# Cross attention: one head per row half of the PE array, score and exp tiles issued in pairs on opposite halves, value bias folded into the output bias

**Profiler page.** The page is one execution under the profiler, slowest core; times in us unless marked ns, Lnnn a source line. Parts: engine busy times, 40 slices in busy tenths (PEclk is TensorE's granted clock), DMA queues, the critical chain, the costliest instruction groups (busy, mean ns, idle before and its releaser), DMA issues. The chain is left out here.

```text
span 1482.6 us, 22540 instructions
## 1 busy us (share of the span) xinstructions
PE 1231.7 (83%) x5988; PEld 741.0 (50%) x5989; DVE 848.0 (57%) x1840; ACT 639.3 (43%) x1307; POOL 306.6 (21%) x564
## 2 busy tenths in 40 slices
PE   4899999999999999736998998888954784999980
PEld 2444545454454544313454554445433663888870
DVE  4778777777777776124444344434117763666665
ACT  2266565656565665411333333343412342444430
POOL 1001010101010100050312202200002783444440
PEclk9699999999999999967999999999966897999995
DMA  4223232333333222043225414532229884333329
GB/s 114 59 44 80 58 80 59 79 66 79 69 78 79 57 57 54 26 133 86 59 84 144 134 63 118 157 84 74 93 70 293 277 282 123 98 103 96 97 85 340
DMA packets 123142, 156.82 MB, mean 106 GB/s; under 512 B 17872, under 2 KB 95440, under 8 KB 123088
## 3 DMA queue, kind: packets, MB, share of 16 engines
q1 hardware_dynamic: 114256, 133.94, 33.8%
q0 software_dynamic: 6528, 17.90, 3.2%
q10 hardware_dynamic: 2304, 4.33, 0.8%
HBM read 70.33 MB, written 45.30 MB: 78 GB/s over the span
## 5 line engine op out<-in xcount | busy, mean ns | idle before, releaser
L489 DVE TENSOR_REDUCE xa_row_max<-xa_ps_s 128x1 f32<-128x512 f32 x512 | 329.5, 685 | 139.9 <-PE xa_ps_s L600 138.8
L386 ACT ACTIVATE xa_probs<-xa_ps_t 128x512 f32<-128x512 f32 x512 | 285.1, 596 | 182.9 <-PE xa_ps_t L611 181.7
L600 PE MATMUL xa_ps_s<-xa_k_slab,xa_q_slab 96*128 96x512 f32 x512 | 247.6, 490 | 15.6 <-DVE xa_row_max L489 7.9
L611 PE MATMUL xa_ps_t<-xa_q_slab,xa_k_slab 100*128 100x512 f32 x512 | 210.6, 415 | 3.3 <-ACT xa_probs L386 3.3
L600 PEld LDWEIGHTS xa_ps_s<-xa_k_slab,xa_q_slab 96*128 96x128 f32 x512 | 99.9, 196 | 178.5 <-DVE xa_row_max L489 151.1
L623 PE MATMUL xa_ps_o<-xa_probs,xa_v_aug 128*32 128x512 f32 x1024 | 136.4, 605 | 1.1 <-ACT xa_probs L386 0.9
L1083 ACT ACTIVATE sa_probs<-sa_ps_t 128x512 f32<-128x512 f32 x128 | 74.2, 594 | 131.3 <-PE sa_ps_t L1291 131.1
L1166 DVE TENSOR_REDUCE sa_row_max<-sa_ps_s 128x1 f32<-128x512 f32 x128 | 83.4, 685 | 64.7 <-PE sa_ps_s L1281 63.9
L611 PEld LDWEIGHTS xa_ps_t<-xa_q_slab,xa_k_slab 100*128 100x128 f32 x512 | 97.3, 191 | 27.7 <-ACT xa_probs L386 15.2
L309 POOL TENSOR_TENSOR xa_tick<-xa_tick 128x1 f32<-128x1 f32 x40 | 7.7, 192 | 450.7 <-PE xa_ps_o L623 371.7
L963 POOL TENSOR_TENSOR sa_tick<-sa_tick 128x1 f32<-128x1 f32 x80 | 15.6, 200 | 376.4 <-ACT sa_squares L1047 256.0
(11 more groups left out here) (222 smaller groups left out, 2271.3 us busy)
## 6 DMA issues: line engine op xcount, KB each, us to landing
mo_x_rows<-rows_x_scratch SPq DMA_DIRECT2D x72, 129.0 KB, 2.1
xa_k_slab<-xa_k_hi SPq DMA_DIRECT2D x128, 64.0 KB, 2.4
xa_q_slab<-xa_q_hi SPq DMA_DIRECT2D x64, 128.0 KB, 2.3
mo_x_rows<-x_tok_scratch SPq DMA_DIRECT2D x16, 512.0 KB, 6.2
mo_stage<-in_w13T SPq DMA_DIRECT2D x9, 512.0 KB, 6.2
xa_xt<-in_x SPq DMA_DIRECT2D x8, 512.0 KB, 3.6
xa_k_slab<-xa_k_lo SPq DMA_DIRECT2D x64, 64.0 KB, 2.3
xa_q_slab<-xa_q_lo SPq DMA_DIRECT2D x32, 128.0 KB, 2.4
```

Of the source, the lines that this page charges most:

```text
L386: act.activation(probs[:, i % 8, :], ps_t[:, i % T_BANKS, :], ACT.Exp, scale=DK ** -0.5).then_inc(exp_done, 1)
L489: dve.tensor_reduce(row_max[:, par, t, c:c + 1], ps_s[:, i % S_BANKS, :], AX.X, ALU.max).then_inc(max_done, 1)
L600: pe.matmul(ps_s[:, i % S_BANKS, :], q_slab[0:96, 2 * p + c // 2, t * P:(t + 1) * P], k_slab[0:96, HP * p + c, :], start=True, stop=True). ...
L611: pe.matmul(ps_t[:, i % T_BANKS, :], k_slab[0:100, HP * p + h, c * P:(c + 1) * P], q_slab[0:100, 2 * p + h // 2, :], start=True, stop=True ...
```

**Old kernel.**

| what | value |
|---|---|
| time, median of 3 | 1484.96 us (1482.71 to 1501.37) |
| span of the profiled execution | 1482.6 us |
| TensorE (PE) busy | 1231.7 us, 83% |
| VectorE (DVE) busy | 848.0 us, 57% |
| ScalarE (ACT) busy | 639.3 us, 43% |
| GpSimd (POOL) busy | 306.6 us, 21% |
| mean granted TensorE clock | 0.919 |
| window 200 to 340 us (cross attention): PE, DVE, ACT busy of 140 us | 135.1, 105.6, 85.9 us; clock 1.00 |

**Task.**

```python
x = x + jnp.tanh(g_xattn[0]) * _L0_xattn_ref(_layernorm(x), ctx_512, ctx_512, Wq, bq, Wk, bk, Wv, bv, Wo, bo)

qh = (q @ Wq + bq).reshape(B, LQ, HEADS, D_K).transpose(0, 2, 1, 3)
kh = (k @ Wk + bk).reshape(B, LKV, HEADS, D_K).transpose(0, 2, 1, 3)
vh = (v @ Wv + bv).reshape(B, LKV, HEADS, D_K).transpose(0, 2, 1, 3)
scores = jnp.einsum('bhqd,bhkd->bhqk', qh, kh) / np.sqrt(D_K)
out = jnp.einsum('bhqk,bhkd->bhqd', softmax(scores), vh)
return out.transpose(0, 2, 1, 3).reshape(B, LQ, D_MODEL) @ Wo + bo
```

**Modification.** Each head gets its own row half: the split rows of the even head of a slab lie in partitions 0 to 47, those of the odd head in 64 to 111, with the maxima's two rows behind them (48, 49 and 112, 113). The key slab then needs no zeros and no copy per head, so it has 8 slabs instead of 16; it is filled with ones once by GpSimd, and the initial rows from DRAM go. Score tiles run head by head in an order (`score_tile`) that makes the score tile and the exp tile of one pair use opposite halves; side tasks "A" move ahead of the third pair instead of between the second score and exp tile. A pack is loaded by 12 transfers instead of 9, of the same total size. The negated maxima are split into high and low on VectorE before they are turned (two small operations a pack, and transposes of 8 columns instead of 4), so that ScalarE copies both at once and VectorE's low part behind the transpose goes. The value bias is no longer added to the values: bv @ Wo is computed once at the start and joins the gated output bias; ScalarE instead of VectorE copies the values out of PSUM.

```diff
-A_AT, PV_AT = 1, 1
+A_AT, PV_AT = 2, 1
+KP = P // 2
+KS = 3 * DK
+KT = KS + 2
...
-        key_init = sb("key_init", [P, 2, T])
...
-        k_slab = sb("k_slab", [P, HEADS, T], F32R)
+        k_slab = sb("k_slab", [P, SLABS, T], F32R)
...
-        PACK_LOAD = 9 * 16
+        PACK_LOAD = 12 * 16
...
+        def score_tile(i):
+
+            return i // HP, i % HP ^ 1
...
-                for r, ks in enumerate((k_hi, k_lo, k_hi)):
+
+                def spread(words, parts):
                     for a in range(2):
-                        lo = 32 * p + DK * a
-                        sp.dma_start(k_words[32 * r + DK * a:32 * r + DK * a + DK, HP * p + a:HP * p + HP:2, :],
-                                     ks[lo:lo + DK, :, :].bitcast(F32)).then_inc(pack_loaded[p], 16)
+                        for r, part in enumerate(parts):
+                            at, lo = KP * a + DK * r, 32 * p + DK * a
+                            sp.dma_start(words[at:at + DK, 2 * p:2 * p + 2, :], part[lo:lo + DK, :, :].bitcast(F32))\
+                              .then_inc(pack_loaded[p], 16)
+
+                spread(k_words, (k_hi, k_lo, k_hi))
...
-                for r, qs in enumerate((q_hi, q_hi, q_lo)):
-                    sp.dma_start(q_words[32 * r:32 * r + 32, 2 * p:2 * p + 2, :], qs[32 * p:32 * p + 32, :, :].bitcast(F32))\
-                      .then_inc(pack_loaded[p], 16)
+                spread(q_words, (q_hi, q_hi, q_lo))
...
+            pool.memset(k_words, 1.0).then_inc(gp_set, 1)
...
-                    act.mul(m_hi[:, :], bank(kind, i)[0:HP, :], -1.0).then_inc(m_hi_ready, 1)
+                    act.copy(m_rows[:, :], bank(kind, i)[0:2 * HP, :]).then_inc(m_ready, 1)
+                elif kind == "V":
+                    act.wait_ge(v_done, 2 * b + i + 1)
+                    if not first:
+                        act.wait_ge(v_ready, QT * b)
+                    act.copy(v_new[:, 2 * i:2 * i + 2, :].rearrange("p t d -> p (t d)"), bank(kind, i)).then_inc(v_new_ready, 1)
...
-            act.copy(k_slab[:, 1::2, :], key_init[:, 1:2, :].broadcast_to([P, HEADS // 2, T])).then_inc(slabs_set, 1)
...
-                elif kind == "m":
-                    dve.wait_ge(m_hi_ready, b + 1)
-                    dve.scalar_tensor_tensor(out=m_lo[:, :], in0=bank(kind, i)[0:HP, :], scalar=-1.0,
-                                             in1=m_hi[:, :].bitcast(F32), op0=ALU.mult, op1=ALU.subtract)\
-                       .then_inc(m_lo_ready, 1)
-                elif kind == "V":
-                    dve.wait_ge(v_done, 2 * b + i + 1)
-                    if not first:
-                        dve.wait_ge(v_ready, QT * b)
-                    dve.tensor_tensor(v_new[:, 2 * i:2 * i + 2, :], bank(kind, i).rearrange("p (t d) -> p t d", d=D),
-                                      bv_sb[:, :].unsqueeze(1).broadcast_to([P, 2, D]), ALU.add).then_inc(v_new_ready, 1)
...
+            def split_maximum(n, par, first=False):
+
+                dve.wait_ge(max_done, 16 * n + 16)
+                if not first:
+                    dve.wait_ge(m_turned, n)
+                dve.tensor_scalar(m_tok[:, :, 0:HP], row_max[:, par, :, :], -1.0, None, ALU.mult).then_inc(m_split, 1)
+                dve.wait_ge(m_split, 2 * n + 1)
+                dve.scalar_tensor_tensor(out=m_tok[:, :, HP:2 * HP], in0=row_max[:, par, :, :], scalar=-1.0,
+                                         in1=m_tok[:, :, 0:HP].bitcast(F32), op0=ALU.mult, op1=ALU.subtract)\
+                   .then_inc(m_split, 1)
...
-                pe.matmul(ps_s[:, i % S_BANKS, :], q_slab[0:96, 2 * p + c // 2, t * P:(t + 1) * P],
-                          k_slab[0:96, HP * p + c, :], start=True, stop=True).then_inc(s_ready, 1)
+                t, j = score_tile(i)
+                rows, slab = slice(KP * (j % 2), KP * (j % 2) + KS), 2 * p + j // 2
+                pe.matmul(ps_s[:, i % S_BANKS, :], q_slab[rows, slab, t * P:(t + 1) * P], k_slab[rows, slab, :],
+                          start=True, stop=True).then_inc(s_ready, 1)
...
-                pe.matmul(ps_t[:, i % T_BANKS, :], k_slab[0:100, HP * p + h, c * P:(c + 1) * P],
-                          q_slab[0:100, 2 * p + h // 2, :], start=True, stop=True).then_inc(st_ready, 1)
+                rows, slab = slice(KP * (h % 2), KP * (h % 2) + KT), 2 * p + h // 2
+                pe.matmul(ps_t[:, i % T_BANKS, :], k_slab[rows, slab, c * P:(c + 1) * P], q_slab[rows, slab, :],
+                          start=True, stop=True).then_inc(st_ready, 1)
...
                     for h in range(HP):
-                        if scores:
-                            max_scores(n, sp_, c, h, sb_)
                         if h == A_AT:
                             for t in tasks(b, k, "A", first, last):
                                 task(*t, before(b, k, "A", *t[:2], first, last))
+                        if scores:
+                            max_scores(n, sp_, HP * c + h, sb_)
                         exp_scores(b, p, c, h, first)
...
+            pe.wait_ge(gbo_step, 1)
+            for h in range(DH):
+                mm = pe.matmul(ps_o[:, 0:D], bv_wide[:, h, :], wo_sb[:, h, :], start=(h == 0), stop=(h == DH - 1))
+            mm.then_inc(bv_done, 1)
```

More of the change, by code:

```diff
@@ L64, in cross_attention @@
         bk_sb = sb("bk", [P, DH])
-        bv_sb = sb("bv", [P, D])
+        bv_sb = sb("bv", [P, DH])
+        bv_wide = sb("bv_wide", [P, DH, P])
         bo_sb = sb("bo", [P, D])
@@ L92, in cross_attention @@
         row_max = sb("row_max", [P, 2, QT, HP])
-        m_hi = sb("m_hi", [HP, T], F32R)
-        m_lo = sb("m_lo", [HP, T], F32R)
+        m_tok = sb("m_tok", [P, QT, 2 * HP], F32R)
+        m_rows = sb("m_rows", [2 * HP, T], F32R)
         probs = sb("probs", [P, 8, T])
@@ L111, in cross_attention @@
         gate_ready = sem("gate_ready")
-        gbo_ready = sem("gbo_ready")
-        slabs_set = sem("slabs_set")
+        bv_done = sem("bv_done")
+        gbo_step = sem("gbo_step")
         x_loaded = sem("x_loaded")
@@ L134, in cross_attention @@
         max_done = sem("max_done")
+        m_split = sem("m_split")
         m_turned = sem("m_turned")
-        m_hi_ready = sem("m_hi_ready")
-        m_lo_ready = sem("m_lo_ready")
+        m_ready = sem("m_ready")
         m_loaded = [sem(f"m_loaded{i}") for i in range(2)]
@@ L200, in freed @@
                     "O": [(o_normed, 4 * b + i + 1)], "T": [(oT_copied, 2 * b + i + 1)], "W": [(x1_ready, 2 * b + i + 1)],
-                    "m": [(m_hi_ready, b + 1), (m_lo_ready, b + 1)]}[kind]
+                    "m": [(m_ready, b + 1)]}[kind]
         def before(b, k, place, kind, i, first, last):
@@ L228, in _ @@
                 sp.dma_start(dst[:, :], src).then_inc(consts, 16)
-            sp.dma_start(key_init[:, :, :], key_rows).then_inc(consts, 16)
             for dst, src in ((wq_sb, wq), (wo_sb, wo)):
@@ L233, in _ @@
                 sp.dma_start(dst[:, :], src).then_inc(consts, 16)
-            for dst, src in ((bv_sb, bv), (bo_sb, bo), (gate, g_xattn)):
+            for h in range(DH):
+                sp.dma_start(bv_sb[:, h:h + 1], bv.rearrange("(h p o) -> h p o", p=P, o=1)[h]).then_inc(consts, 16)
+            for dst, src in ((bo_sb, bo), (gate, g_xattn)):
                 sp.dma_start(dst[:, :], src.partition_broadcast(P)).then_inc(consts, 16)
@@ L238, in load_pack @@
                 if first and p == 0:
-                    sp.wait_ge(slabs_set, 3)
+                    sp.wait_ge(gp_set, 4)
                 if p == 0:
@@ L252, in load_pack @@
                         sp.wait_ge(split, 2 * b + 2)
-                for r, qs in enumerate((q_hi, q_hi, q_lo)):
-                    sp.dma_start(q_words[32 * r:32 * r + 32, 2 * p:2 * p + 2, :], qs[32 * p:32 * p + 32, :, :].bitcast(F32))\
-                      .then_inc(pack_loaded[p], 16)
+                spread(q_words, (q_hi, q_hi, q_lo))
             def load_max(n, p, first=False):
-                sp.wait_ge(m_hi_ready, n + 1)
-                sp.wait_ge(m_lo_ready, n + 1)
+                sp.wait_ge(m_ready, n + 1)
                 if not first:
                     sp.wait_ge(st_ready, 16 * n - 48)
-                for r, m in ((96, m_hi), (98, m_lo)):
+                for a in range(2):
                     for i in range(2):
-                        sp.dma_start(q_words[r:r + 2, 2 * p + i, :], m[2 * i:2 * i + 2, :].bitcast(F32))\
+                        sp.dma_start(q_words[KP * a + KS:KP * a + KT, 2 * p + i, :], m_rows[2 * a + i::HP, :].bitcast(F32))\
                           .then_inc(m_loaded[p % 2], 16)
@@ L346, in _ @@
             deviation(0, True)
-            pool.wait_ge(gbo_ready, 1)
+            pool.wait_ge(gbo_step, 3)
             for c in range(QT):
@@ L414, in _ @@
                 task("Q", i, 0, True)
+            for i in range(2):
+                task("V", i, 0, True)
             task("m", 3, 0, True)
@@ L482, in task, with row_maximum @@
```

(50 more changed lines are left out.)

**Outcome.** Slower: a run takes 1.8% more time than it did.

| | before | after |
|---|---|---|
| time, median | 1484.1 us | 1518.5 us (1504.5 to 1527.9) |
| ratio | | 1.0177, 95% interval 1.0102 to 1.0252: slower, by 1.0 to 2.5% |
| span of the profiled execution | 1482.6 us | 1515.8 us |
| mean granted TensorE clock | 0.919 | 0.885 |
| last matmul of the output product of cross attention starts at | 625.7 us | 656.2 us |

The longest of the four executions after counts as a slow one, so the ratio leaves it out. Of the 33.2 us between the two profiled spans, 30.5 us lie in cross attention. "Half clock" is the sum of the stretches in which the granted clock stands at 1.2 GHz instead of 2.4 GHz, by the clock records of the trace; it is known for the profiled execution of each kernel alone.

A forecast was written before the change was run, and what follows sets the result against it. TensorE, working in order, was taken to pace cross attention, with VectorE's maxima limiting the gain; eight batches at 5.6 us (45 us) plus 3 us at the start took 1485 us to 1437 us, range 1400 to 1476.

The forecast's parts named there:

- The pairs overlap: Cross attention: two tiles of a pair on disjoint row halves run together, taking some 0.94 us of TensorE's work from a step.
- The rival that the forecast named, halves that do not overlap: Weight loads and mode changes serialise pairs, longer pack loads stall scores 1 to 2 us a batch: about 1495 us; no separate chance.
- Steps without side tasks gain about 0.35 us: Cross attention, 8 of a batch's 16 steps: from 3.54 us to 3.15 to 3.2 us each, VectorE's maxima plus waiting remaining.
- 0.4 us of waiting behind the value products: Steps without tasks: VectorE has 2.74 us of maxima plus some 0.4 us while value products hold back the third score.
- Six steps with tasks gain about 0.6 us each: Cross attention, six steps a batch that TensorE bounds: about 0.6 us less each; the two with statistics and normalisation gain little.
- Longer pack loads cost 0.8 us a batch: Three more loads a pack, some 0.62 us each, add 1.9 us of issue in a shrinking window; 0.8 us taken off.
- The start gains 3 us: Start of the kernel: perhaps 3 us saved, beside the 45 us from eight batches.

**Why the prediction was wrong.**

The forecast was 1437 us, 48 us faster; the kernel took 1518.5 us, 34 us slower.

**The main cause: with half the rows, TensorE lost its full clock.** The step that failed: the forecast took every duration at full clock, and its sum has no term for what the change does to the clock. Before, score tiles (for the row maxima) and exp tiles (for the exponentials) used 96 and 100 of the array's 128 rows and cross attention ran at 2.4 GHz from 61 us to 614 us. After, they used 48 and 50 (a pair side by side covers 98 rows, but for the time of one tile), and the time at half clock (1.2 GHz) in cross attention rose from 37.5 to 146.8 us. That the rows do this is shown by the kernel before with its tiles cut to 48 and 50 rows, nothing paired and no instruction moved (part of the products is left out, so the values differ too): 1619.6 us instead of 1484 us, with 286.7 us of half clock, although TensorE had been equally busy up to the fall (14.69 us of 15, against 14.68 us with all rows). The reverse agrees, with the values of the result kept: the changed kernel with tiles over all 64 rows of a half took 1503.1 us, with 78.5 us of half clock. At one place in the last batch, steps 7 to 10, TensorE did the same work in 15 us with either number of rows (13.46 us busy in both); with 48 and 50 rows the clock then fell, with 64 rows it held. The Trainium skill, "TensorE: Matmul & The Clock Gate", section "What's actually happening", says that activity releases a throttle; the traces agree that the clock follows what the array does, and add that a matmul of the same length and place over fewer rows does not hold it as well. The rows do not explain all of the half clock: of the 109 us that came with the change, 41 us stay with 64 rows, and in the kernel before, at 96 and 100 rows, moving the side tasks as the change does brought 14 us.

The size, as an estimate: no batch of the changed kernel ran at full clock throughout. Put together from steps at full clock, in the run with 64 rows, one comes to 70.5 to 71.2 us (the upper figure with step 3 as it was where step 1 was at full clock too). Its batches 1 to 6 took 440.6 us, 13.4 to 17.6 us more than six of these; its last batch 71.7 us, where the run with 64 rows took 61.4 us; and the stretch behind the last batch, mostly at 1.2 GHz, 17.3 us instead of 14.5 us before. That is 26 to 31 us of the 34 us lost that go with the half clock, whatever brought it on.

**The pairs overlap: right.** Score and exp tile start 0.01 us apart, where neighbours stood 0.23 us apart before. The rival that the forecast named, halves that do not overlap, did not hold; the kernel is slower for another reason.

**Steps without side tasks gain about 0.35 us: the term was mis-sized.** Of the 16 steps of a batch these gained 0.16 us (3.54 to 3.38 us), except steps 9 and 12 with 0.4 us and step 15 with 0.04 us. The forecast gave VectorE 0.4 us of waiting behind the value products; it measured 0.81 us beside 2.57 us of maxima. With two score banks VectorE runs dry during the 1.0 us of value products and then waits for the first score tile to come through (its maximum started 0.54 us after the tile), however quickly TensorE issues the pair. Overlap bought TensorE more waiting, not a shorter step.

**Six steps with tasks gain about 0.6 us each: wrong.** Steps 4, 5 and 7 did (5.63 to 5.17, 4.79 to 4.29, 7.28 to 6.61 us). But steps 0, 2, 3, 6, 8 and 11 grew, by 0.24 to 0.70 us, together 2.7 us, and took back most of it: at full clock a batch gained at most 0.6 us where 5.6 us were forecast. Part of this is the moved side tasks, which now stand right behind the value products, with VectorE and ScalarE out of tiles: in the kernel before, that move alone made a batch at full clock 1.0 us longer and the time 1499.5 us, the latter also because the clock gave way around step 1. In the changed kernel with 64 rows, putting the tasks back made the time 1490.8 us instead of 1503.1 us. Put back without the 64 rows it made no gain (1522.2 us), with 150.2 us of half clock. In step 11, TensorE waits 1.56 us for the two split operations on VectorE (the row below, from the timeline of the changed kernel), where before it had waited 0.67 to 0.69 us for the last maximum only; in step 3 the same wait grew from some 0.15 us to 0.98 us. Steps 3 and 11 hold none of the moved tasks and did not grow when these alone were moved in the kernel before, so the split is the likely cause of their 0.74 us; I did not run it by itself.

```profile
481.35 0.60 PE L587 MATMUL xa_ps_m<-xa_ident,xa_m_tok 128*8 128x128 f32 x4 [1.56 <-DVE xa_m_tok L503]
```

**Longer pack loads cost 0.8 us a batch: not seen as such.** From 100 to 500 us, score tiles waited 2.0 us in all for a slab. (The row that the forecast took 0.62 us an issue from shows two in 1.35 us, 0.68 each.) **The start gains 3 us: no.** The first step begins at 57.6 us, before at 57.4 us.

What stays open: with 64 rows and the tasks put back in the changed kernel the time is still 0.3 to 0.7% above that of before, although batches without half clock are 1.3 to 1.5 us shorter. In its trace are 15.9 us of half clock in the first batch, 3.4 to 6.8 us in five others, and a first step 3 us later (4 us with the 64 rows alone; both clear the query slab first). What brings on the half clock that 64 rows leave is not shown; whether the change would win with the clock full throughout was not tried.

**What to carry to other kernels.**

Row tiling gives TensorE's time back only if something else was not about to set the pace: count the engine that drains the tiles, including its wait while TensorE does other work, before crediting overlap. And put the clock into the sum: when a change lowers the number of active rows of tiles that fill most of TensorE's time, look at the granted clock first, because halving the rows alone made the kernel before 9% slower. If a tile has room in its part of the array, try it with the spare rows filled with zeros: that gave back some 15 us here. Do not move tasks behind a long matmul group if the engines behind TensorE then have no tile in hand: that made a batch 1.0 us longer here.

**What the runs showed of the hardware that was not expected.**

- The granted clock depends on how many rows of the array the matmuls use, at equal length, distance and busy time: in the kernel before, 96 and 100 rows kept 2.4 GHz from 80 to 600 us (mean 1.00), 48 and 50 rows gave a mean of 0.81. Added rows count although nearly all of them hold zeros on the query side: 64 rows instead of 48 and 50 took the changed kernel from 0.94 to 0.97.
- Score tiles over 48, 64 or 96 rows with 512 columns had the same length at full clock (0.39 to 0.40 us in a row of tiles).
- In the kernel before with half the rows, the half clock between 80 and 600 us came in stretches of 24 to 48 us (and the end of one from the start of the kernel), with stretches of 37 to 61 us at full clock between them, and then 171 us without a fall, though the loop body is the same in batches 1 to 6; I did not find what ends or spares a stretch.
